# Mixture-of-experts tiles with the expert weights stationary, and scatter-adds ordered by expert

### Which function is being tuned?

```python
# x2d: 16*175 = 2800 rows of 192; E = 16, TOPK = 2, FF = 384
def moe_ffn(x2d, w_router, w_gate_up, w_down):
    probs = jax.nn.softmax(x2d @ w_router, axis=-1)
    vals, idx = jax.lax.top_k(probs, TOPK)
    vals = vals / jnp.sum(vals, axis=-1, keepdims=True)
    combine = jnp.sum(jax.nn.one_hot(idx, E) * vals[..., None], axis=1)
    out = jnp.zeros_like(x2d)
    for e in range(E):
        gate, up = jnp.split(x2d @ w_gate_up[e], 2, axis=-1)
        h = jax.nn.silu(gate) * up
        out = out + combine[:, e:e + 1] * (h @ w_down[e])
    return out
```

### What was edited?

The matmuls for gate and up swap their operands. A 128x128 block of the expert's weights is now the stationary operand and the 128 transposed rows move, so the product has hidden units on partitions and rows along the free axis, which is the form that the down projection takes; the hidden tile is no longer transposed. Each of the four former matmuls becomes three, one per block of 128 hidden units. All of the tile's gate and up weights (128x1152) are copied by ScalarE into a double buffer, in place of the 64x384 slice; the copy of the transposed hidden tile falls away.

The scatter-adds count on two semaphores, by the parity of the tile. A small table says for each tile which count it needs of the other parity: all earlier adds where the tile's expert differs from that of the tile before, and only the first otherwise. SyncE reads the table, waits, and passes each tile's clearance on to GpSimd. A result buffer is still written only after the add that last read it has landed. The row loads of SyncE follow the new counts.

```diff
+    c["added"] = np.broadcast_to((16 * ((np.arange(NMT) + 1) // 2)).astype(np.float32), (2, NMT)).copy()
...
-        gate_half = sb_in(ctx, "gate_half", [128, 2, FF])
+        staged = sb_in(ctx, "staged", [128, 2, EW3])
...
-        hb = sb_in(moe, "hb", [MT, 2, FF])
-        hT = sb_in(moe, "hT", [MT, 2, 3, MT])
+        hT = sb_in(moe, "hT", [MT, 2, FF])
...
             def load(k, slot, turn):
 
-                wait(sp, s_add, 16 * (k - NX + 1))
+                if not isinstance(k, int):
+                    sp.wait_ge(s_add[slot % 2], 16 * (NX // 2) * (turn - 1) + 16 * (slot // 2 + 1))
...
+            def clear(k, u):
+
+                other = sp.value_load(tother[0:1, bass.ds(k, 1)], min_val=16, max_val=16 * (NMT // 2))
+                sp.wait_ge(s_add[1 - u], other)
+                sp.sem_inc(s_clear, 1)
+
+            sp.wait_ge(SM["tother"], 1)
+            clear(1, 1)
+            clear(2, 0)
             with sp.Fori(1, NMT // NX) as i:
                 for r in range(NX):
                     load(NX * i + r, r, i)
+                    clear(NX * i + r - NX + 3, (r + 3) % 2)
+            for k in range(NMT - NX + 3, NMT):
+                clear(k, k % 2)
...
             def add(k, u, slot):
                 wait_apart(pool, s_y, k + 1)
                 if not isinstance(k, int) or k:
-                    wait_apart(pool, s_add, 16 * k)
+                    wait_apart(pool, s_clear, k)
...
-                                        compute_op=ALU.add).then_inc(s_add, 16)
+                                        compute_op=ALU.add).then_inc(s_add[u], 16)
...
-            def stage_half(k, u, need=None):
+            def stage(k, u, need=None):
 
                 e = act.value_load(texp[0:1, bass.ds(k, 1)], min_val=0, max_val=E - 1)
                 if need is not None:
                     act.wait_ge(SM["we"], need)
-                act.copy(gate_half[KH:128, u], wgu[KH:128, bass.ds(e * EW3 + 2 * FF, FF)]).then_inc(s_ghalf, 1)
+                act.copy(staged[:, u], wgu[:, bass.ds(e * EW3, EW3)]).then_inc(s_staged, 1)
...
-            def hT_copy(k, u):
-                act.wait_ge(s_hTp, k + 1)
-                act.copy(hT[:, u], bank[1][:, 0:FF].rearrange("p (m t) -> p m t", m=3)).then_inc(s_hT, 1)
-
             def tile(k, u, last=0):
 
-                hT_copy(k, u)
                 if last < 1:
                     xgT_copy(k + 2, u)
                 if last < 2:
                     silu(k + 1, 1 - u)
-                if last < 1:
-                    stage_half(k + 2, u, weights_of(k + 2) if isinstance(k, int) and k + 2 < NX else None)
+                if not isinstance(k, int) or k + 3 < NMT:
+                    act.wait_ge(s_up, k + 2)
+                    stage(k + 3, 1 - u, weights_of(k + 3) if isinstance(k, int) and k + 3 < NX else None)
...
-            for k in range(NX - 2):
+            for k in range(NX - 3):
                 tile(k, k % 2)
             act.wait_ge(SM["we"], WE_ALL)
-            for k in range(NX - 2, NX):
+            for k in range(NX - 3, NX):
                 tile(k, k % 2)
...
+            ch.link(dve.tensor_tensor(tother_f[:, 1:NMT], texp_f[0:1, 1:NMT], texp_f[0:1, 0:NMT - 1], ALU.not_equal))
+            ch.link(dve.tensor_tensor(tother_f[:, 1:NMT], tother_f[:, 1:NMT], added[0:1, 1:NMT], ALU.mult))
+            dve.tensor_scalar(tother[:, 1:NMT], tother_f[:, 1:NMT], 16.0, None, ALU.max).then_inc(SM["tother"], 1)
...
-                dve.tensor_tensor(hb[:, u], UP[u][:, 0:FF], sg[:, u], ALU.mult).then_inc(s_h, 1)
+                dve.tensor_tensor(hT[:, u], UP[u][:, 0:FF], sg[:, u], ALU.mult).then_inc(s_h, 1)
...
-            def result(k, u):
-
-                wait(dve, s_add, 16 * (k - 1))
+            def result(k, u, before):
+
+                wait(dve, s_add[u], before)
                 dve.wait_ge(s_dn, k + 1)
...
-            def up(k, u, e, part, need=None):
+            def up(k, u, part):
 
                 pe.wait_ge(s_xgT, k + 1)
-                if need is not None:
-                    pe.wait_ge(SM["we"], need)
+                pe.wait_ge(s_staged, k + 1)
                 dst = (GATE, UP)[part][u]
-                pe.matmul(dst[:, 0:FF], xgT[:, u, part, :], wgu[:, bass.ds(e * EW3 + part * FF, FF)], start=True, stop=False,
-                          skip_group_check=True)
-
-            def halves(k, u, e):
-
-                pe.wait_ge(s_ghalf, k + 1)
-                pe.matmul(GATE[u][:, 0:FF], xgT[KH:128, u, 1, :], gate_half[KH:128, u, :], start=False, stop=True,
-                          skip_group_check=True).then_inc(s_gated, 1)
-                pe.matmul(UP[u][:, 0:FF], xgT[0:KH, u, 0, :], wgu[0:KH, bass.ds(e * EW3 + 2 * FF, FF)], start=False, stop=True,
-                          skip_group_check=True).then_inc(s_up, 1)
-
-            def transpose_h(k, u):
+                for m in range(3):
+                    pe.matmul(dst[:, m * MT:(m + 1) * MT], staged[:, u, part * FF + m * MT:part * FF + (m + 1) * MT], xgT[:, u, part, :],
+                              start=m == 0, stop=False, skip_group_check=True)
+
+            def halves(k, u):
+
+                for m in range(3):
+                    at = slice(m * MT, (m + 1) * MT)
+                    w = slice(2 * FF + m * MT, 2 * FF + (m + 1) * MT)
+                    gated = pe.matmul(GATE[u][:, at], staged[KH:128, u, w], xgT[KH:128, u, 1, :], start=False, stop=True,
+                                      skip_group_check=True)
+                    upped = pe.matmul(UP[u][:, at], staged[0:KH, u, w], xgT[0:KH, u, 0, :], start=False, stop=True,
+                                      skip_group_check=True)
+                    if m == 2:
+                        gated.then_inc(s_gated, 1)
+                        upped.then_inc(s_up, 1)
+
+            def down(k, u, e):
+
                 pe.wait_ge(s_h, k + 1)
-                for m in range(3):
-                    ins = pe.transpose(bank[1][:, m * MT:(m + 1) * MT], hb[:, u, m * MT:(m + 1) * MT], ident[:])
-                ins.then_inc(s_hTp, 1)
-
-            def down(k, u, e):
-
-                pe.wait_ge(s_hT, k + 1)
                 wait(pe, s_y, k)
                 for m in range(3):
-                    ins = pe.matmul(bank[2][:, 0:D], hT[:, u, m, :], wdn[:, bass.ds(e * (3 * D) + m * D, D)], start=m == 0, stop=m == 2)
+                    ins = pe.matmul(bank[2][:, 0:D], hT[:, u, m * MT:(m + 1) * MT], wdn[:, bass.ds(e * (3 * D) + m * D, D)], start=m == 0, stop=m == 2)
                 ins.then_inc(s_dn, 1)
 
             def tile(k, u, slot, turn, last=0):
 
 
                 if last < 2:
-                    need = weights_of(k + 1) if isinstance(k, int) and k + 1 < NX else None
-                    e_next = expert_of(k + 1)
-                    up(k + 1, 1 - u, e_next, 0, need)
-                transpose_h(k, u)
-                if last < 2:
-                    up(k + 1, 1 - u, e_next, 1)
+                    up(k + 1, 1 - u, 0)
+                    up(k + 1, 1 - u, 1)
                 if last < 1:
                     transpose_rows(k + 2, u, slot, turn)
                 if last < 2:
-                    halves(k + 1, 1 - u, e_next)
+                    halves(k + 1, 1 - u)
                 down(k, u, expert_of(k))
```

More of the change, by code:

```diff
@@ L130, in build @@
         tileno = sb_in(ctx, "tileno", [MT, NMT])
+        added = sb_in(ctx, "added", [2, NMT])
         run = sb_in(ctx, "run", [MT, E])
@@ L140, in build @@
         tstart = sb_in(ctx, "tstart", [1, NMT], I32)
+        tother = sb_in(ctx, "tother", [1, NMT], I32)
         rexp = sb_in(ctx, "rexp", [MT, NMT])
@@ L250, in build @@
         tstart_f = sb_in(table, "tstart_f", [MT, NMT])
+        tother_f = sb_in(table, "tother_f", [1, NMT])
         table.close()
@@ L281, in build @@
         s_w1 = sem("s_w1")
-        SM = {n: sem("s_" + n) for n in ("c3 we base ms rr3 m back mTp mT logit logit_in gap ex sel sel_b cum cum_read slot texp count fill fill_b").split()}
+        SM = {n: sem("s_" + n) for n in ("c3 we base ms rr3 m back mTp mT logit logit_in gap ex sel sel_b cum cum_read slot texp tother count fill fill_b").split()}
         s_xg = [sem(f"s_xg{i}") for i in range(NX)]
         s_rows = [sem(f"s_rows{u}") for u in range(2)]
-        s_xgTp, s_xgT, s_gated, s_up, s_sg, s_h, s_hTp, s_hT, s_dn, s_y, s_add = (
-            sem(n) for n in "s_xgTp s_xgT s_gated s_up s_sg s_h s_hTp s_hT s_dn s_y s_add".split())
-        s_ghalf = sem("s_ghalf")
+        s_xgTp, s_xgT, s_gated, s_up, s_sg, s_h, s_dn, s_y = (
+            sem(n) for n in "s_xgTp s_xgT s_gated s_up s_sg s_h s_dn s_y".split())
+        s_add = [sem(f"s_add{u}") for u in range(2)]
+        s_staged = sem("s_staged")
+        s_clear = sem("s_clear")
         SEM = {}
@@ L422, in _ @@
                 sp.dma_start(t_[:], a[n]).then_inc(s_w2, 16)
-            for t_, n in ((before, "before"), (erank, "erank"), (tileno, "tileno"), (region, "region"), (outrow, "outrow"),
```

(50 more changed lines are left out.)

### Where does the old version spend its time?

How to read it: one execution, slowest core, us unless ns; L and a number is a source line. 1 busy time by engine, 2 the same in 40 slices (tenths; PEclk the granted TensorE clock), 3 DMA queues, 4 the chain that set the end, 5 groups by cost and what they waited for, 6 DMA issues and landing times.

```text
span 1037.1 us, 22442 instructions
## 1 busy us (share of the span) xinstructions
PE 874.8 (84%) x6232; PEld 661.6 (64%) x6233; DVE 548.6 (53%) x1734; ACT 413.4 (40%) x1490; POOL 403.0 (39%) x537
## 2 busy tenths in 40 slices
PE   0039998999859999999998999998359999999993
PEld 0027887888647788777786778776226555555552
DVE  4385864545424667676776677765523233233331
ACT  3121111211114566665565566655024444444441
POOL 2154871433321232353545263633523333333343
PEclk9999997999955999998999899997669999999997
DMA  3421227000011122222222211220273222222220
GB/s 100 136 81 51 62 80 257 0 0 0 4 32 30 29 57 58 67 71 75 73 63 74 69 51 35 53 56 23 62 246 45 44 43 40 42 44 42 42 35 3
DMA packets 69120, 61.56 MB, mean 59 GB/s; under 512 B 19476, under 2 KB 64769, under 8 KB 68437
## 3 DMA queue, kind: packets, MB, share of 16 engines
q1 hardware_dynamic: 53109, 48.07, 16.1%
q0 software_dynamic: 14784, 11.86, 7.0%
q10 hardware_dynamic: 1152, 0.80, 0.2%
HBM read 31.98 MB, written 17.26 MB: 47 GB/s over the span
## 4 chain that ended last, share of the span: by engine, by line
PE 38%; DMA 22%; SPq 17%; issue 9%; DVE 7%; POOL 3%; ACTq 1%; ACT 1%; POOLq 1%; DVEq 0%
DMA out<-ys,stream_rows 18%; SPq L447 9%; SPq L443 5%; PE proj L1499 4%; PE outp L1563 4%; PE sc L1397 4%; PE sc L1531 3%; PE o_bank L1443 3%; PE o_bank L1554 3%; PE sc L1420 3%; PE spare_bank L1542 2%; SPq L386 2%; PE misc L1420 2%; PE proj L1508 1%; DMA H<-sorted_d 1%
## 5 line engine op out<-in xcount | busy, mean ns | idle before, releaser
L689 POOL DMA_INDIRECT out<-ys,stream_rows x60 | 92.5, 1541 | 179.6 <-DVE ys L1355 122.1
L786 ACT ACTIVATE pr<-sc,shift 88x88 f32<-88x88 f32 (+1 forms) x384 | 137.1, 365 | 37.6 <-DVE shift L1164 33.2
L798 ACT COPY pT<-spare_bank 88x352 f32<-88x352 f32 x144 | 64.6, 449 | 129.0 <-PE spare_bank L1542 129.0
L1164 DVE TENSOR_REDUCE shift<-sc 88x2 f32<-88x176 f32 (+1 forms) x192 | 73.3, 421 | 55.4 <-PE sc L1531 50.9
L1499 PE MATMUL proj<-xrT,w 96*128 96x176 f32 (+1 forms) x512 | 98.2, 338 | 3.7 <-DVE turn_s L1156 3.1
L596 POOL TENSOR_TENSOR rot<-turn_c,turn_s 96x176 f32<-96x176 f32 (+1 forms) x64 | 38.4, 601 | 146.1 <-DVE turn_s L1156 63.7
L1355 DVE TENSOR_SCALAR ys<-sc,wv_ 128x192 f32<-128x192 f32 x60 | 25.1, 418 | 127.8 <-DMA out<-ys,stream_rows 127.3
L1499 PEld LDWEIGHTS proj<-xrT,w 96*128 96x128 f32 (+1 forms) x512 | 82.4, 197 | 9.2 <-DVE turn_s L1156 5.1
L1175 DVE TENSOR_TENSOR pr<-pr,rden 88x352 f32<-88x352 f32 x144 | 86.1, 624 | 3.3
L1734 PEld LDWEIGHTS sc<-wdn,hT 128*128 128x128 f32 x360 | 56.9, 189 | 42.6 <-issue 42.6
L1563 PE MATMUL outp<-wout,oT 128*88 128x192 f32 x384 | 83.2, 358 | 0.4 <-ACT oT L806 0.4
(11 more groups left out here) (215 smaller groups left out, 1821.0 us busy)
## 6 DMA issues: line engine op xcount, KB each, us to landing
qT<-rot SPq DMA_DIRECT2D x384, 22.0 KB
stream_rows<-rows_d SPq DMA_DIRECT2D x60, 98.0 KB, 1.9
wgu<-in_wgu SPq DMA_DIRECT2D x9, 576.0 KB, 4.3
wdn<-in_wdn SPq DMA_DIRECT2D x2, 2304.0 KB, 11.3
kT<-rot SPq DMA_DIRECT2D x192, 22.0 KB
X<-in_x SPq DMA_DIRECT2D x4, 750.0 KB
wgu<-in_wgu SPq DMA_DIRECT2D x1, 2304.0 KB, 12.8
all_scores<-scores_d SPq DMA_DIRECT2D x4, 488.3 KB
```

The lines of the kernel that those rows point to most:

```text
L689: pool.indirect_dma_start(out=out.rearrange("b t d -> (b t) d"), out_offset=bass.IndirectOffsetOnAxis(ap=xg[:, slot, D:D + 1].bitcast(I32) ...
L786: ins = act.activation(pr[:, s % 2, e, m * w:(m + 1) * w], sc3[0:T, (2 * s + e) % 3, m * w:(m + 1) * w], ACT.Exp, bias=shift[:, s % 2, e, ...
L1164: dve.tensor_reduce(shift[:, s % 2, e], src, AX, ALU.max, negate=True).then_inc(s_shift, 1)
```

### How long did it take before?

| what | value |
|---|---|
| time, median of 3 runs | 1038.9 us (1035.81 to 1045.06) |
| profiled execution: its own time | 1038.91 us |
| profiled execution: span | 1037.1 us |
| TensorE matmul busy | 874.8 us (84%) |
| TensorE weight load busy (overlaps matmul) | 661.6 us (64%) |
| VectorE busy | 548.6 us (53%) |
| ScalarE busy | 413.4 us (40%) |
| GpSimd busy | 403.0 us (39%) |
| window 900 to 950 us: TensorE, weight load, VectorE, ScalarE, GpSimd busy | 47.71, 29.05, 15.12, 21.34, 18.37 us |
| granted TensorE clock in that window | 1.00 |

### Did it help?

Faster: a run takes 3.4% less time than it did.

The changed kernel takes 1004.2 us (median, 998.85 to 1009.72) against 1038.7 us before: a ratio of 0.966, 95% interval 0.959 to 0.973, 34.5 us saved. Its profiled execution took 1003.19 us, with a span of 1000.7 us.

A forecast was written before the change was run, and what follows sets the result against it. The prediction held that scatter-adds bound the expert stage, with TensorE just behind, and that TensorE would bound it afterwards. Sixty tiles save 42 us, less 5 us, about 37 us, giving 1002 us, between 983 and 1022.

The forecast's parts named there:

- the adds bound the stage before: Expert tiles, kernel before: scatter-adds, each waiting for the one before, repeat every 4.34 us and set the pace.
- TensorE was only just behind, so that freeing the adds alone could give little: Expert tiles, kernel before: TensorE takes 4.23 us between down projections, against 4.34 us per add, so freed adds give little.
- the tile loses the transposes, 0.33 us, and the address read, 0.25 us: TensorE's expert tile: three hidden-tile transposes, 0.33 us, and the address read ahead of gate, about 0.25 us, fall away.
- 24 short passes cost gate and up no extra time: Gate and up in the expert tiles: 24 passes of 128 columns take no longer than eight of 384.
- The strongest way to slower: Gate and up: weight loads not hidden, a pass 0.19 instead of 0.11 us, tile about 6 us, kernel near 1140 us.
- TensorE would then bound the stage: Expert tiles after the change: adds of one expert overlap, two in flight, so TensorE sets a tile near 3.6 us.
- the forecast 2.1: ScalarE in an expert tile: with a copy three times as wide and another lost, near 2.1 us, below TensorE's tile.
- 60 tiles at 4.3 less 3.6 us save 42 us: Whole expert stage: sixty tiles shortened from 4.3 to 3.6 us each save 42 us.
- 5 us go back for staged weights and expert borders: Expert stage: 5 us taken off the saving, for the last weight load needed a tile earlier and for expert borders.

### Why the total was right and two of its terms were not

The forecast was 1002 us and the kernel takes 1004.2. The main cause of the 34.5 us is that in the kernel before each scatter-add waited for the one before it, which spaced the 60 adds at 4.28 us on average while TensorE's own tile needed 3.86 us. Ordering the adds by expert alone, with the old matmuls, gave a ratio of 0.975, 25 us less than the 1042.5 us that the kernel before took beside it; the new matmuls alone, with the adds as before, gave 0.998, nothing that can be measured. Both together give 0.966: once the adds are off the path, the new matmuls shorten the tile to 3.59 us. This second step is shown by the distance of the tiles; in total time the intervals of 0.975 and 0.966 still overlap.

- **That the adds bound the stage before.** Right. With the adds ordered one by one and a shorter TensorE tile, the adds still started 4.31 us apart, and the down projections waited 37.5 us in all for the result's buffer.

- **That TensorE was only just behind, so that freeing the adds alone could give little.** Wrong, and this was the step that failed. The prediction took the 4.23 us from one down projection to the next, in the middle of the stage, for TensorE's own need, or 4.04 without the hold of 0.19 us that the trace names there. But every tile there had been held by the adds. Where nothing held it, among the stage's first tiles, the same tile took 3.86 us, and with only the adds freed it took 3.85 to 3.86 us for nearly the whole stage. The named waits hid this: in the kernel before they come to 6.3 us for the down projections of all 60 tiles, where freeing the adds gave 25. A held tile (912.67 to 917.01, 4.34 us) is 0.48 us longer than a free one: 0.21 us ahead of the down projection that ends it, 0.17 from the down projection to gate (1.25 in place of 1.08), and 0.10 from gate to the transposes of the hidden tile (0.75 in place of 0.65).

- **That the tile loses the transposes, 0.33 us, and the address read, 0.25 us.** The first was right: the three transposes take 0.33 us in the chain of waits of the kernel with only the adds freed, and are gone after. The second was no gain once the adds were freed: with the address read kept and the adds freed, gate starts 1.08 us after the down projection, the same as in the changed kernel. With the new matmuls and the adds still held it was 1.07 us. So the wider gap of the kernel before stood only where the hold and the address read came together. 4.23 - 0.33 - 0.25 came to the right tile, near 3.6 us, by luck: the start was 0.37 us too long and the cut 0.31 us too large.

- **That 24 short passes cost gate and up no extra time.** Right within 0.06 us: six passes of 128 columns take 0.67 us where two of 384 took 0.65, twice in a tile, and the halves run from 0.86 us before the down projection as against 0.85. Each weight load is 0.19 to 0.20 us long, but they overlap the matmuls and each other, and a pass follows every 0.11 us. The strongest way to slower, weight loads that are not hidden and a tile of 6 us, did not happen. The Trainium skill, "TensorE: Matmul & The Clock Gate", section "LDWEIGHTS (loading the stationary operand)", puts a load at its columns divided by 1.2, in ns, an estimate of 107 ns for 128 columns. In the trace of the changed kernel a load follows the one before every 0.11 us, close to that, but a single load lasts 0.19 to 0.20 us, and the measurement decides. The same page of the Trainium skill, in "The mechanism", says that a weight load overlaps matmuls in flight "only when row_grp differs", and beside that lets a load to the background weight buffer be pulled ahead of them. In the same trace loads and matmuls on the same 128 rows overlap: the six loads of gate run from 884.22 us for 0.80 us, its six matmuls from 884.38 for 0.83, and the measurement decides.

- **That TensorE would then bound the stage.** Right: the chain of waits in the stage's middle holds nothing but matmuls, TensorE is busy 50.00 of 50 us and its weight loads 45.97, and after the start the tile stays at 3.59 to 3.60 us. ScalarE, with the wide copy of 1.15 us, is busy 28.18 of 50 us, 2.0 us for a tile, near the forecast 2.1. The Trainium skill, "Perfetto Trace Analysis", section "Identifying the Most-Contended Engine", asks that TensorE's headroom be judged by the share of its peak rate and by weight-load busy time, and not by matmul busy time. This trace agrees: in the kernel before matmul busy stood at 47.71 of 50 us while the adds held every tile, and rose only to 50.00, weight load from 29.05 to 45.97.

- **That 60 tiles at 4.3 less 3.6 us save 42 us.** Right, through the tile that came out by luck: from the first add to the last the stage took 252.3 us before (776.32 to 1028.66) and 218.1 after (774.03 to 992.15), 34.2 us less, or 41.8 without the loss of the next item.

- **That 5 us go back for staged weights and expert borders.** Too small, and for other reasons. ScalarE waited 0.7 us for the last weights, before and after; expert borders cost TensorE nothing, as the tiles keep 3.60 us across adds that SyncE holds until 4.3 us after the one before. What was lost is 7.6 us at two tiles near the start: the first add took 7.47 us, and the next two adds and a row load stood one behind the other after it. With the second and third add freed, and with them that row load, the late tiles vanish, and the stage is 7.0 us shorter in the trace. With the row load only moved ahead of the clearances 6.0 us of the loss stayed, and no difference in time is shown.

### What carries over to other kernels?

Read an engine's own pace from a stretch where nothing holds it, such as a stage's first tiles, and not from the held stretch less the named wait: here the down projections' named waits came to 6.3 us in all, where freeing the adds gave 25. Where two limits seem to lie close together, ask of each part of a change what it gives alone; here one part was worth 25 us, the other nothing until the first was in. And where one queue issues both transfers and clearances in order, look at the first turn of the loop: a wait written for the steady state can hold everything behind one slow transfer.

### What did the runs show of the hardware?

A float32 matmul appears as two passes, each with a weight load of its own. Six passes of 128 columns with loads of 128 columns took 0.67 us, one every 0.11 us, where two passes of 384 columns took 0.65, so at this size the load costs next to nothing; weight loads were busy 92% of the window (45.97 of 50 us).

A scatter-add of 128 rows took 3.1 to 3.5 us from its start to landing in the stage's middle, and 7.47 us while the last expert weights arrived (423 GB/s from 770 to 775 us, 320 in the next 5 us). The first add of four further profiles fell into the same transfer and took 6.9 to 7.8 us. In the kernel before it started later in that transfer, and the next add, which waited for it, came 5.04 us after it and not 8.47; that the transfer is what slows it is likely, and no run sets it apart.

After TensorE had been busy only 0.81 of the 5 us from 785 to 790, with a mean granted clock of 0.87, the clock was 0.50 from 790 to 795, its lower level of 1.2 GHz, and 0.95 in the next window. The idle stretch of 4.4 us and the slow clock behind it cost 7.6 us together.
